# Masked attention: rough products ahead of the products with v, four strided slot transfers per set; expert weights folded in fp32

### What is the reference?

```python
# masked attention: 16 heads of 8
qs = _split_heads(query @ Wq + bq); ks = _split_heads(key @ Wk + bk); vs = _split_heads(value @ Wv + bv)
scores = jnp.einsum('bhqd,bhkd->bhqk', qs, ks) / jnp.sqrt(jnp.float32(8))
scores = jnp.where(m == 0, -jnp.inf, scores)
x = jnp.einsum('bhqk,bhkd->bhqd', jax.nn.softmax(scores, axis=-1), vs)
x = x.transpose(0, 2, 1, 3).reshape(query.shape[0], -1, 128) @ Wo + bo
# 8 experts, hidden 256, each weight with a low-rank part of rank 16
base = jnp.einsum('td,ehd->teh', xf, W)
low = jnp.einsum('ter,ehr->teh', jnp.einsum('td,erd->ter', xf, A), B)
h = base + low + b          # for W1, W3, and W2 the other way round
g = jax.nn.silu(h1) * h3
y = jnp.einsum('te,ted->td', gates, y_e)    # gates: softmax of the two best experts
```

### What does the change do?

Three parts. (1) In a step of masked attention the fourth rough product stands ahead of `times_v(b, 0)`, `turn_peaks` ahead of the projections for later sets, and on VectorE the fourth maximum ahead of the residual. (2) The columns of Wq and Wk (and the biases) of layer 1 are put in the order (group, dimension, head in group), so that q goes to its slots in 4 transfers of every fourth partition in place of 16 of eight partitions each. (3) The expert weights are folded in fp32: W is transposed in fp32 into PSUM and a fp32 product of 16 rows is added; the float16 parts of W, A and B are gone. The loads of x and the small ones go first, those of the expert weights last, each weight with a semaphore of its own, and the folds are the last work of the block.

```diff
@@ preparing block
-                sp.dma_start(bb1_s[:, :, :], ...)   # bb3, bb2, a1, a3, a2, w1, w3, w2 here, ahead of x
+                sp.wait_ge(padded, 1)               # after the loads of x, small ones and context
+                sp.dma_start(bb1_s[:, :, 0:R], ...).then_inc(lora_loaded, 16)
+                ...
+                for q in range(4):
+                    rows = slice(32 * q, 32 * q + R)
+                    for to, a in ((a1_s, a1), (a3_s, a3)):
+                        sp.dma_start(to[rows, :, :], a.rearrange("(j t) r d -> t r j d", t=2)[q // 2]).then_inc(lora_loaded, 16)
+                    sp.dma_start(a2_s[rows, :, :], a2.rearrange("(j q) r h -> q r j h", q=4)[q]).then_inc(lora_loaded, 16)
+                sp.dma_start(w1_s[:, :, :], w1.rearrange("e (c p) d -> p (e c) d", p=P)).then_inc(up_loaded[0], 16)
+                ...
@@ scalar, vector and gpsimd
-                for pair_, src in W_SPLITS: ... activation to float16 (ScalarE), subtract (GpSimd)
-                for pair_, src in A_SPLITS: ... activation to float16 (ScalarE), subtract (VectorE)
-                for t in (bb1_T, bb3_T, bb2_T, a1_p, a3_p, a2_p):
-                    last = dve.memset(t[:, :, :, :], 0.0)
+                for t in (bb1_s, bb3_s, bb2_s):
+                    last = dve.memset(t[:, :, R:32], 0.0)
@@ tensor
-                        pe.matmul(where, w[0], ident16[:, :], start=True, stop=False)
-                        pe.matmul(where, w[1], ident16[:, :], start=False, stop=False)
-                        last = product(pe, where, a, bT, start=False)
+                    for q in range(4):
+                        for i in range(4):
+                            to, w, _, _ = of(q, i)
+                            pe.matmul(to, w, ident[:, :], start=(i == 0), stop=False, is_transpose=True)
+                    for i in range(4):
+                        for q in range(4):
+                            to, _, a, bT = of(q, i)
+                            last = pe.matmul(to, a, bT, start=False, stop=(i == 3))
@@ masked attention, sync
-                        for h in range(H):
-                            rows = slice(D1 * h, D1 * h + D1)
-                            sp.dma_start(q_slots[rows, par, h % HG, :, :, :], q_all[rows, :, :, :])\
+                        for i in range(HG):
+                            sp.dma_start(q_slots[i:P:HG, par, i, :, :, :], q_all[i:P:HG, :, :, :])\
                               .then_inc(slots_loaded[par], 16)
@@ masked attention, vector
                                 maxima(a, 2)
+                                maxima(a, 3)
                             if before:
                                 residual(b - 1)
                             if after:
-                                maxima(a, 3)
                                 clip_peaks(a, (j + 1) % T)
@@ masked attention, tensor
                                 mask_scores(a, at, ap, 0)
                                 rough(a, at, ap, 2)
-                            times_v(b, j, par, 0)
-                            if after:
                                 mask_scores(a, at, ap, 1)
                                 rough(a, at, ap, 3)
+                            times_v(b, j, par, 0)
                             if before:
                                 output(b - 1)
                             times_v(b, j, par, 1)
                             if after:
                                 mask_scores(a, at, ap, 2)
+                                turn_peaks(a)
                             ...                      # projections for later sets
-                            if after:
-                                turn_peaks(a)
                             times_v(b, j, par, 2)
```

More of the change, by code:

```diff
@@ L74, in gated_layers @@
         minus_one_at = sb("minus_one_at", [P, H, P], BF16)
-        slot_of = sb("slot_of", [P, HG])
         experts = sb("experts", [P, E])
@@ L181, in gated_layers @@
             rows_s = stage_sb("rows_s", [NCOL, P])
+            rows_p = stage_sb("rows_p", [2 * E * C + 2, P])
             one_minus_mu = stage_sb("one_minus_mu", [P, 2])
@@ L190, in gated_layers @@
             w2_s = stage_sb("w2_s", [P, E, C * P])
[L191 to L208, removed]
+            a1_s = stage_sb("a1_s", [P, E * C // 4, P])
+            a3_s = stage_sb("a3_s", [P, E * C // 4, P])
+            a2_s = stage_sb("a2_s", [P, E // 4, C * P])
+            bb1_s = stage_sb("bb1_s", [P, E * C, 32])
+            bb3_s = stage_sb("bb3_s", [P, E * C, 32])
+            bb2_s = stage_sb("bb2_s", [P, E, 32])
+            bb1_T = stage_sb("bb1_T", [P, E * C // 4, P])
+            bb3_T = stage_sb("bb3_T", [P, E * C // 4, P])
+            bb2_T = stage_sb("bb2_T", [P, E // 4, P])
             qk_loaded = sem("qk_loaded")
@@ L214, in gated_layers @@
             lora_loaded = sem("lora_loaded")
-            up_loaded = sem("up_loaded")
-            SMALL, MATS, LORA, UP = 12 * 16, 7 * 16, 6 * 16, 3 * 16
+            up_loaded = [sem(f"up_loaded{i}") for i in range(3)]
+            SMALL, MATS, LORA = 12 * 16, 7 * 16, (3 + 3 * 4) * 16
             ident_ready = sem("ident_ready")
@@ L224, in gated_layers @@
             padded = sem("padded")
[L225 to L228, removed]
+            rows_placed = sem("rows_placed")
             gain_ready = sem("gain_ready")
@@ L239, in flat, with by_slot @@
                 return t.rearrange("p c d -> p (c d)")
+            def by_slot(t):
+                return t.rearrange("p (g i r) -> p g r i", i=HG, r=D1)
             def turns():
@@ L245, in turns @@
                         yield [src[:, c * P:(c + 1) * P] for c in cs], flat(dst[:, 4 * half_:4 * half_ + 4, :])
[L246 to L249, removed]
                 yield ([mix_s[:, c, :] for c in range(3)] + [wg_s[:, :]], mix_T[:, :])
                 yield [rows_s[:, :]], cols[:, :]
+                for src, dst, n in ((bb1_s, bb1_T, E * C), (bb3_s, bb3_T, E * C), (bb2_s, bb2_T, E)):
+                    yield ([src[:, 4 * j:4 * j + 4, :].rearrange("p u r -> p (u r)") for j in range(n // 4)], flat(dst[:, :, :]))
             TURNS = list(turns())
             NT = len(TURNS)
-            A_SPLITS = [(p[0:R], a[:, :, :]) for p, a in ((a1_p, a1_s), (a3_p, a3_s), (a2_p, a2_s))]
-            W_SPLITS = [(p, w[:, :, :]) for p, w in ((w1_p, w1_s), (w3_p, w3_s), (w2_p, w2_s))]
-            FOLDS = G + 3 * (E * C // 4)
+            MIX, ROWS, BB = G, G + 1, G + 2
+            FOLDS = G + 3 * 4
             def fold_target(n, part):
@@ L264, in fold_target @@
                     return qk0[:, part, first:first + 2 * HG - 1:2, :]
-                which, q = divmod(n - G, E * C // 4)
-                return (up1, up3, down)[which][:, part, 4 * q:4 * q + 4, :]
-            MID = G + 2
+                which, q = divmod(n - G, 4)
+                if which < 2:
+                    return (up1, up3)[which][:, part, :, :].rearrange("p (j q) d -> p q j d", q=4)[:, q]
+                return down[:, part, :, :].rearrange("p (j q c) d -> p q j c d", q=4, c=C)[:, q]
             JOBS = ([("turn", n) for n in range(G)] + [("fold", n) for n in range(G)]
-                    + [("turn", n) for n in range(G, NT - 2)] + [("fold", n) for n in range(G, MID)]
-                    + [("turn", NT - 2), ("turn", NT - 1)] + [("fold", n) for n in range(MID, FOLDS)])
+                    + [("turn", n) for n in range(G, NT)] + [("fold", n) for n in range(G, FOLDS)])
             PLACE = {job: at for at, job in enumerate(JOBS)}
             def has_lo(job):
-                return job[0] == "fold" or isinstance(TURNS[job[1]][1], list)
+                return job[0] == "fold"
             LO_BEFORE = [sum(map(has_lo, JOBS[:at])) for at in range(len(JOBS) + 1)]
@@ L283, in parts @@
                 if job[0] == "fold":
-                    return [fold_target(job[1], w) for w in range(2)], place[:, :].rearrange("p (c d) -> p c d", d=P)
-                dst = TURNS[job[1]][1]
-                dst = dst if isinstance(dst, list) else [dst]
+                    n = job[1]
+                    if n >= G + 2 * 4:
+                        return [fold_target(n, w) for w in range(2)], place[:, :].rearrange("p (j c d) -> p j c d", c=C, d=P)
+                    return [fold_target(n, w) for w in range(2)], place[:, :].rearrange("p (c d) -> p c d", d=P)
+                dst = [TURNS[job[1]][1]]
                 return dst, place[0:dst[0].shape[0], 0:dst[0].shape[1]]
-            heads = stage_sb("heads", [P, H])
             block = prep.enter_context(nc.Block())
@@ L295, in _ @@
                 sp.dma_start(wk0_s[:, :], wk0).then_inc(qk_loaded, 16)
[L296 to L304, removed]
                 sp.dma_start(xs[:, :, :], x.rearrange("b s d -> s b d")).then_inc(x_loaded, 16)
@@ L322, in _ @@
                     load_ctx(sp, ctx_in, c, c, ctx_loaded)
+                sp.wait_ge(padded, 1)
```

(120 more changed lines are left out.)

### What did one profiled run look like?

The page is one execution under the profiler, slowest core; times in us unless marked ns, Lnnn a source line. Parts: engine busy times, 40 slices in busy tenths (PEclk is TensorE's granted clock), DMA queues, the critical chain, the costliest instruction groups (busy, mean ns, idle before and its releaser), DMA issues. The chain is left out here.

```text
span 1116.4 us, 34980 instructions
## 1 busy us (share of the span) xinstructions
PE 967.7 (87%) x12162; PEld 678.6 (61%) x12207; DVE 829.7 (74%) x2033; ACT 669.9 (60%) x1324; POOL 592.9 (53%) x878
## 2 busy tenths in 40 slices
PE   3559999999999999969349888898849999999997
PEld 3537877777777778747215544454426666666665
DVE  6968888888888888847437666776527777777775
ACT  4527767777677777636217666666526666666664
POOL 3844545555545555543506676677635555554554
PEclk9769999999999999988769999999859999999999
DMA  9230000000000000000000000000000000000000
GB/s 249 59 86 11 12 10 9 12 12 9 9 9 11 12 9 9 6 1 1 0 16 18 15 16 14 14 17 16 2 1 2 11 11 11 0 9 9 9 9 11
DMA packets 36915, 20.92 MB, mean 19 GB/s; under 512 B 20790, under 2 KB 32364, under 8 KB 36844
## 3 DMA queue, kind: packets, MB, share of 16 engines
q1 hardware_dynamic: 35228, 18.72, 7.1%
q10 hardware_dynamic: 1616, 1.25, 0.4%
HBM read 12.61 MB, written 2.10 MB: 13 GB/s over the span
## 5 line engine op out<-in xcount | busy, mean ns | idle before, releaser
L660 POOL TENSOR_TENSOR prob_lo<-prob,prob_hi 128x512 f16<-128x512 f32 x128 | 148.1, 1157 | 183.0 <-ACT prob_hi L699 183.0
L1781 POOL TENSOR_TENSOR g_s<-g,g_s 128x512 f16<-128x512 f32 x128 | 145.6, 1158 | 141.7 <-ACT g_s L1814 141.7
L1350 POOL TENSOR_TENSOR pr_lo<-pr,pr_hi 128x512 f16<-128x512 f32 x128 | 143.9, 1156 | 95.2 <-ACT pr_hi L1393 95.2
L1913 DVE SCALAR_TENSOR_TENSOR g<-bank,cols,silu 128x512 f32<-128x512 f32 x128 | 94.0, 747 | 42.9 <-ACT silu L1807 22.1
L698 ACT ACTIVATE prob<-bank 128x512 f32<-128x512 f32 x128 | 76.3, 596 | 81.1 <-PE bank L934 78.0
L1807 ACT ACTIVATE silu<-bank,cols 128x512 f32<-128x512 f32 x128 | 86.8, 684 | 59.8 <-PE bank L117 58.8
L1392 ACT ACTIVATE pr<-bank 128x512 f32<-128x512 f32 x128 | 80.5, 629 | 49.2 <-PE bank L1614 49.2
L115 PE MATMUL bank<-xcT,qk 128*128 128x128 f16 x512 | 95.6, 224 | 11.4 <-DVE v_s L782 7.6
L1814 ACT ACTIVATE g_s<-g 128x512 f16<-128x512 f32 x128 | 79.8, 628 | 33.1 <-DVE g L1913 21.2
L115 PE MATMUL bank<-zT,up 128*128 128x512 f16 x256 | 98.1, 383 | 0.0
L117 PE MATMUL bank<-zT,up 128*128 128x512 f16 x256 | 98.0, 383 | 0.0
(11 more groups left out here) (301 smaller groups left out, 3426.6 us busy)
## 6 DMA issues: line engine op xcount, KB each, us to landing
ctx_in<-ctx SPq DMA_DIRECT2D x32, 64.0 KB, 1.8
ctxT<-xcT SPq DMA_DIRECT2D x32, 64.0 KB, 2.0
q_slots<-q_all SPq DMA_DIRECT2D x128, 16.0 KB
x_out<-acc SPq DMA_DIRECT2D x8, 256.0 KB, 2.3
w_s<-L_ffn_W SPq DMA_DIRECT2D x1, 1024.0 KB, 10.3
k_groups<-k_all SPq DMA_DIRECT2D x32, 32.0 KB, 1.9
wq_s<-L_xattn_w_q SPq DMA_DIRECT2D x1, 512.0 KB, 4.1
wk_s<-L_xattn_w_k SPq DMA_DIRECT2D x1, 512.0 KB, 5.3
```

The source lines that it names most:

```text
L660: pool.tensor_tensor(prob_lo[:, par, :], prob[:, par, :], prob_hi[:, par, :], ALU.subtract).then_inc(problo_done, 1)
L1350: pool.tensor_tensor(pr_lo[:, g, :], pr[:, g, :], pr_hi[:, g, :], ALU.subtract).then_inc(c_lo, 1)
L1781: pool.tensor_tensor(g_s[:, e % 2, c, 1, :], g32[:, c, :], g_s[:, e % 2, c, 0, :], ALU.subtract).then_inc(g_lo, 1)
L1913: dve.scalar_tensor_tensor(out=g32[:, c, :], in0=H3B[c][:, :], scalar=b3_col[:, C * e + c:C * e + c + 1], in1=silu[:, c, :], op0=ALU.add, ...
```

### How fast was the old version?

| | before |
|---|---|
| time, median of 3 (lowest to highest) | 1121.76 us (1116.78 to 1122.09) |
| the profiled execution: its time, its span | 1118.15 us, 1116.4 us |
| busy: PE, DVE, ACT, POOL | 87%, 74%, 60%, 53% |
| mean granted clock of TensorE | 0.942 |

### What was predicted before the run?

Masked attention was taken as bound by a loop of waits through TensorE, GpSimd and VectorE, with no engine full. Sum: 1121.8 - 19 (order) - 12 (preparing block) = 1091 us, with 1074 to 1108 holding it 8 times in 10.

### Faster or slower?

New time over old: 0.9703, so faster.

| | before | after |
|---|---|---|
| time, median of four runs each (lowest to highest) | 1120.61 us (1116.78 to 1122.09) | 1087.1 us (1084.34 to 1088.3) |
| ratio, 95% interval | | 0.9703 (0.9671 to 0.9735) |
| the profiled execution: its time, its span | 1118.15 us, 1116.4 us | 1088.3 us, 1086.5 us |
| attention 0 starts (first xn) | 61.9 us | 50.5 us |
| first peaks' copy of masked attention | 581.5 us | 561.6 us |

The forecast was 1091 us, faster. Differences of the table's marks place the gain: 11.4 us in the preparing block, 8.6 us more up to the first peaks' copy, 10.8 us more over the 31 tiles up to the last one; from there to the end the kernel after takes some 0.9 us longer (1086.5 - 777.7 against 1116.4 - 808.5). The mean granted clock of TensorE was 0.942 before and 0.945 after.

The account below looks back on a forecast made before the run.

Parts of the forecast that it names:

- its second term: Masked attention: four slot transfers in place of sixteen are worth about nothing, since they aren't waited for.
- its third: Masked attention: the new order takes 6.7 us a tile against 7.32, 0.6 us a tile, 19 us over 31.
- The preparing block: Start of kernel: without VectorE's splits and TensorE's 20 us wait, it ends at about 50 us, not 61.9, saving 12 us.
- the loads, put at 33 us: Preparing block: the folds wait for the last loads, which end at 33 us.
- The price of the fp32 transposes: Preparing block: four take 0.86 us, a weight's sixteen 3.4 us, some 6 us with low-rank product and last splits.
- The forecast's way to a slower kernel: Preparing block: TensorE idles, its clock halves, fp32 folds take twice as long; block ends near 72 us, time 1130; slower: 0.03.
- The slot transfers aren't waited for: Masked attention: q's transfers to its slots hold nothing up, so four in place of sixteen are worth about nothing.
- The order: Masked attention: fourth rough product fills TensorE's wait for GpSimd's low part, fourth maximum follows third; 0.6 us a tile, 19 us.
- The next limit is GpSimd, 6.7 us a tile: Masked attention: third low part ready at about 4.65 us, then product with v, mask and scores need about 2 us more.
- no engine is full: Masked attention before the change: at 7.32 us a tile no engine is full; a loop of waits ends last.

### Why was the prediction right, and which of its steps were not?

The change gained 33.5 us (1120.61 to 1087.1 us, ratio 0.9703, 0.9671 to 0.9735) where 31 were forecast. Three parts make it: the preparing block (11.1 us less with it alone), four transfers in place of sixteen (8.6 us) and the place of the fourth rough product (9.4 us for the new order, which hangs on it). The forecast had 12, nothing and 19 us for them. That the sum was close is luck: its second term was about 9 us too small and its third about 9 us too large.

**The preparing block: right.** The forecast was an end near 50 us in place of 61.9, since TensorE no longer waits 20 us for VectorE's 11.5 us split of A. Attention 0 starts at 50.5 us. With only the preparing block new, the kernel took 1105.83 us beside 1116.9 us for the kernel before, 11.1 us less. Inside, the loads, put at 33 us, let the folds start at 34.8, and three weights took 11.1 us of TensorE plus a tail of 4.6 us where 18 were allowed. The price of the fp32 transposes, 3.4 us for a weight's sixteen, came from the program's first transposes, which ran slowly; later ones took 3.65 us for sixteen at a granted clock of 0.50 and 1.97 us at 1.00. The forecast's way to a slower kernel, folds at the low clock, so came true for one weight of three only, after TensorE had stood idle. The changes inside the block (splits gone, order of the loads, fp32 folds) were not tried one by one.

**"The slot transfers aren't waited for": wrong.** That is the step that failed. It is true inside the stage, and was read from a stretch in its middle. At the stage's head nothing covers them: SyncE issued the sixteen in 11.34 us, k's four transfers stood behind them, and TensorE waited 8.27 us for its first rough product. With four transfers the issue takes 2.42 us. With the old order in both kernels, sixteen transfers took 1105.83 us and four 1097.27 us, 8.6 us less; with the new order sixteen took 1096.45 us against the changed kernel's 1087.1, and the tiles kept 6.96 us. The Trainium skill, "DMA: Bandwidth & Descriptors", section "Issuing engines are not separate DMA queues", says that the time a sequencer takes to initiate a DMA is usually small relative to the DMA itself. Here it wasn't small: one of the four transfers took 0.59 us to issue and 1.9 us from issue to landing, and the issues of the sixteen, one behind the other, were 11.34 us long.

**The order: right in its mechanism, too large in size.** The forecast was that TensorE fills its wait for GpSimd's low part with the fourth rough product, and that 0.6 us a tile, 19 us in all, follows. The mechanism stands. With that product (and the mask beside it) alone put back behind the first product with v, the kernel took 1096.87 us and its tiles 7.28 us each; with the whole old order it took 1097.27 us and the tiles 7.28 us; in the changed kernel they take 6.97. So the rough product's place carries the gain, and the moves of the fourth maximum and of the turned peaks give nothing while it is undone. The mis-sized term is the gain per tile: 0.41 us in 24 ordinary tiles (7.11 us with the old order, 6.70 with the new), and nothing in the six long ones, 7.8 us before and after. Over all 31 that is 0.35 us a tile, 10.8 us.

**"The next limit is GpSimd, 6.7 us a tile": right for one tile in four only.** In the last tile of a set, the long one, GpSimd does 3.4 us of layer norm steps first, and its first low part comes 2.47 us after the first exp in place of 1.24. That hold-up is older than the change and hid its gain there. With the norm's steps in two pieces, one tile apart, these intervals fell from 7.83 to 6.54 us and the kernel to 1074.82 us. In ordinary tiles GpSimd is hardly the limit, and that they take 6.70 us, as forecast, is luck: with a quarter of each low part computed (0.43 us in place of 1.16) they moved by 0.1 us, from 6.69 to 6.59, while only the last four tiles, without projections, fell from 6.40 to 5.66. What the trace shows in that kernel is TensorE all but full, short waits that its rows may hide aside: they fill 6.47 us of an ordinary tile's 6.59 and 5.60 of 5.66 in the last four. In the changed kernel it is 6.31 of 6.71 us. The forecast said that no engine is full and left TensorE's own work out of the next limit. That it is the next limit is read from the traces and wasn't tried by a run that takes work off TensorE. VectorE, which works 3.5 us in a row from the normalization through four maxima to the residual, has a part in the remaining waits at most: it is busy for 75% of the time there.

The Trainium skill, "GPSIMD Engine Reference", section "Engine selection", advises VectorE for elementwise work, with GpSimd about two times slower where there are two inputs. The trace agrees in direction: 1.16 us on GpSimd against 0.69 us for a subtraction of the same 128x512 on VectorE in the preparing block, though that one reads one input from PSUM.

### What carries over to other kernels?

Look at a transfer's price where a stage begins, not only in its steady state: the same sixteen small transfers cost nothing per set and 8 to 9 us once, in issue time alone. Where TensorE waits for another engine, put in that wait the product whose result starts the longest chain elsewhere; here moving the work behind it gave nothing without it. List a loop's periods one by one before multiplying a gain by their number: here every fourth tile had another limit, and splitting that engine's side work over two tiles was worth as much as the whole reordering. And when you name the next limit, add up every engine's own work per tile, that of the engine whose waits you fill first of all.

### What did the runs show of the hardware?

- On SyncE a transfer of 8 partitions (16 KB) took 0.62 us to issue in the median and one of 32 partitions (64 KB) 0.59 us: the price goes by the transfer and hardly by its size. Sixteen transfers of 8 neighbouring partitions and sixteen of every fourth partition were both issued in 11.34 us, so the stride cost nothing. The 64 KB ones landed in 1.9 us.
- A fp32 transpose of 128x128 took the same time written as a matmul with the transpose flag as it did in the kernel's other transposes of that shape: 0.27 us each in the median, 0.11 us from start to start, at a granted clock of 1.00. At 0.50 it was 0.42 us. The program's first sixteen, at 6.4 to 10.1 us, also took 0.42 us each, although the profile gives a granted clock of 1.00 for that stretch. The reason wasn't looked into.
- TensorE's granted clock was 0.50 from 34.8 to 38.4 us, after it had stood idle for 3.0 us at 0.50 already, and 1.00 from 39.5 to 46 us, with the folds running through.
